# Convolution stage begins with the four tiles that stayed in SBUF, and batch 0 is convolved in halves

## The chip, the core and the metric

One core of one Trainium2 chip runs the whole program. The metric is the device time of one execution in microseconds. The kernel before took 1751.82 us as the median of 3 runs (1749.95 to 1752.38).

## What is computed

Four layers, each added to its input after a layer norm: attention a, a mixture of experts, a gated delta rule (attention b), and the same experts again, on x of 4 batches x 1024 tokens x 128 channels, all in fp32. The change touches the end of the first expert layer and the beginning of attention b. Cut to that:

```python
# end of layer 2: x = x + ffn(layernorm(x)); 2 of 8 experts per token
out = out + route[:, e:e + 1] * (h @ w2[e])
...
# begin of layer 3, on xn = layernorm(x); K = 4, pad = 2
q = l2norm(depthwise_conv_silu(silu(xn @ Wq.T + bq), conv_q, n))
k = l2norm(depthwise_conv_silu(silu(xn @ Wk.T + bk), conv_k, n))
v = depthwise_conv_silu(silu(xn @ Wv.T + bv), conv_v, n)
a = sigmoid(xn @ Wa.T + ba); bgate = sigmoid(xn @ Wb.T + bb)
```

The convolution runs along the tokens of a batch: output t takes u[t-2] to u[t+1].

## The kernel before

The program is a row of stages. Each is a block in which every engine has its own list of instructions, written out by hand with its semaphores. A block ends with a barrier: each engine drains and all meet. Then SP clears the stage's semaphores in a block of its own (`Mem.clear`, L104), which ends with a barrier too.

x lives in SBUF as `g.x`, 32 tiles (`NT`) of 128 tokens x 128 channels, 8 to a batch (`TB`). In `moe` the first `ND` = 4 tiles go through all experts densely and never leave SBUF; VectorE adds their result into `g.x` and takes their `bn_stats` there. The other 28 tiles (`NS`) are routed: their rows are stored to `scr.xd` in DRAM, scattered by expert, run in `NPASS` = 83 passes, and added back into `scr.xd` by 28 indirect scatter-adds of POOL (L1209), from `y` with the row numbers in `ids`. SP waits for all 28 (`s_back`, L1153) and, in the first expert layer (`norm_next`), then issues four loads that bring the tiles home into `g.x` (L1159), one to a batch, 256 KB for batch 0 and 512 KB for the others. The second expert layer has no such loads. The block ends behind them.

`project_conv` is the stage after. It works by batch. In it:
- VectorE: `stats(b)` waits for the load of batch b and takes `bn_stats` of its tiles. `spreads(i)` (5 small operations) and `scales(i)` (2) turn statistics into `rstd` and `nmr` for a group of tiles; there are two groups, batch 0 and the rest. Between the two, ScalarE takes the root (`roots`, L1715). `take_turned(b)` copies the two halves of the transposed batch from PSUM (L1776). `convolve(b, w)` does a whole batch of 1024 tokens of one of the three projections: one operation for tap 0 (L1783), three for the others (L1785), each waiting for the one before. The order at the start is stats(0), spreads(0), scales(0), stats(1), stats(2), take_turned(0), stats(3), spreads(1), scales(1); then for each batch convolve 0, convolve 1, take_turned of the next batch, convolve 2.
- ScalarE: `normalise(b)` writes `xn` (8 activations, L1686), `first_silu` writes `u` from the projections (L1695), `gates` (L1702), `second_silu` writes `z` and the squares (L1707, L1711). Sqrt and Silu need different tables, so a change between them has a table load. In the loop the order is normalise(b + 1), gates(b), second_silu(b, 0), second_silu(b, 1), first_silu(b + 1, 0), second_silu(b, 2), first_silu(b + 1, 1 and 2).
- PE: `turn` (8 transposes, L1640), `project` (6 products, each two fp32 passes, L1647), `gates` (L1653), and `sums` (16 products of one column, 32 passes, L1660) for the batch before. The sums of batches 1, 2 and 3 stand behind the last gates. VectorE's last act is to copy them (L1794).
- SP: stores z and the gates, and loads them again by lanes for the next stage. It begins with the load of `g.bo`.

`project(b + 1)` needs both copies of `take_turned(b + 1)`, and `convolve(b + 1, 0)` needs the first two `first_silu` of batch b + 1.

Of the kernel before, what the change touches and what calls it, by code (L numbers as in the profile page):

```python
# [16 lines left out]
P = 128  # L17
H = 16
D = P // H
B = 4  # L20
# [981 lines left out]
def moe(nc, g, ins, scr, phase, layer, norm_next, out=None):  # L1002

    with ExitStack() as ctx:  # L1004
# [55 lines left out]
        ids = m.sb("ids", [P, NS, 2], mybir.dt.uint32)  # L1060
# [6 lines left out]
        y = m.sb("y", [P, NS * P])  # L1067
# [3 lines left out]
        y_d = m.sb("y_d", [P, ND, P])  # L1071

# [68 lines left out]
        def _(sp):  # L1141
# [11 lines left out]
            sp.wait_ge(s_back, landed)  # L1153
# [413 lines left out]
def project_conv(nc, g, ins, scr, sumsq):  # L1567
# [6 lines left out]
    with ExitStack() as ctx:  # L1574
# [30 lines left out]
        s_tap = m.sem("tap")  # L1605
        s_y = m.sems("y", 3)
# [18 lines left out]
        groups = [slice(0, TB), slice(TB, NT)]  # L1625
# [8 lines left out]
        def _(pe):  # L1634
            def turn(b):
                for i in range(HB):
                    pe.wait_ge(s_xn[i], b + 1)
                    wait_used(pe, s_xnT, HB * (b - 1) + i + 1)
                    for t in range(CT):
                        mm = pe.transpose(ps_x[i][:, t * P:(t + 1) * P], xn[:, i, t, :], g.ident[:, :])  # L1640
                    mm.then_inc(s_turn[i], 1)
# [22 lines left out]
            turn(0)  # L1664
            project(0)
            gates(0)

            def body(b, last):
                if not last:
                    turn(b + 1)  # L1670
# [9 lines left out]
        def _(act):  # L1680
            def normalise(b):
                for i in range(HB):
                    wait_used(act, s_turn[i], b)
                    for t in range(CT):
                        tile = b * TB + i * CT + t
                        ins = act.activation(xn[:, i, t, :], g.x[:, bass.ds(tile, 1), :], ACT.Identity,  # L1686
                                             bias=g.nmr[:, bass.ds(tile, 1)], scale=g.rstd[:, bass.ds(tile, 1)])
                    ins.then_inc(s_xn[i], 1)
# [33 lines left out]
            normalise(0)  # L1722
            roots(1)
            act.wait_ge(s_pad, 2)
            for w in range(3):
                first_silu(0, w)

            def body(b, last):
                if not last:
                    act.wait_ge(s_ln, 2)  # L1730
# [1043 lines left out]
```

## Time and profile before

| | us |
|---|---|
| profiled execution, device time | 1749.85 |
| its span | 1748.1 |
| median of 3 runs | 1751.82 |
| busy PE / DVE / ACT / POOL | 1425.5 / 1419.6 / 1013.4 / 359.4 |
| convolution stage, first VectorE instruction to the start of the stage behind | 1017.5 to 1100.5 |

Times of the trace are microseconds from the start of the span. An engine with a small q behind its name is its queue: DMA issues, drains and semaphores are seen there. What stands in brackets behind an instruction is how long its engine was idle before it, and who released it. A granted clock of 1.00 is 2.4 GHz, one of 0.50 is 1.2 GHz. The mean grant over the run was 0.894.

### The profile page before, as it was taken

What the parts mean: (1) busy time and instruction counts of PE and PEld (TensorE: products, weight loads), DVE (VectorE), ACT (ScalarE), POOL (GpSimd) and SP (SyncE); (2) the same over time, 40 slices, a digit from 0 to 9 for tenths busy, and PEclk for the clock granted to TensorE, in tenths of its full rate; (3) what the DMA queues carried; (4) which work ended last, traced back from release to release, by engine and by line L of the source; (5) the groups of instructions that cost most, each with busy time, mean ns of one, the idle gap of its engine ahead of it and who ended that gap; (6) DMA issues with size and microseconds to landing.
All of it is one profiled execution on the core that took longest, in us unless ns stands there. A gap on an engine that the chain in (4) does not pass through costs nothing. (4 is left out here: it accounts for less than half of the span.)

```text
span 1748.1 us, 43073 instructions
## 1 busy us (share of the span) xinstructions
PE 1425.5 (82%) x16328; PEld 849.5 (49%) x16328; DVE 1419.6 (81%) x2716; ACT 1013.4 (58%) x2113; POOL 359.4 (21%) x498
## 2 busy tenths in 40 slices
PE   6699999999999999999799958883610039969997
PEld 3135555455555555546489925641100014435997
DVE  8789999889999999963756569799999989986564
ACT  6258888888888888885546658512542210024564
POOL 7600000000000000000523510000000016555045
PEclk9679999999999999999899977796575569989999
DMA  5521111111111110002121237226224110011222
GB/s 136 149 63 34 33 33 34 34 33 33 34 33 34 34 33 3 3 3 74 71 68 14 26 100 168 54 49 156 62 50 119 43 53 0 1 43 45 59 21 25
DMA packets 88285, 90.00 MB, mean 51 GB/s; under 512 B 20592, under 2 KB 71728, under 8 KB 87568
## 3 DMA queue, kind: packets, MB, share of 16 engines
q1 hardware_dynamic: 73696, 77.20, 17.4%
q0 software_dynamic: 9856, 7.81, 3.0%
q8 instruction: 132, 2.16, 0.5%
q10 hardware_dynamic: 4528, 2.23, 0.5%
q14 instruction: 73, 0.60, 0.1%
HBM read 46.42 MB, written 29.77 MB: 44 GB/s over the span
## 5 line engine op out<-in xcount | busy, mean ns | idle before, releaser
L823 DVE TENSOR_REDUCE att_negmax<-att_ps_max 128x1 f32<-128x1024 f32 x512 | 621.2, 1223 | 74.8 <-PE att_ps_max L691 46.7
L811 ACT ACTIVATE att_probs<-att_ps_prob 128x512 f32<-128x512 f32 x1024 | 556.3, 595 | 136.0 <-PE att_ps_prob L708 132.5
L691 PE MATMUL att_ps_max<-av_k_op,av_q_op 81*32 81x512 bf16 x4096 | 411.5, 394 | 12.9 <-PEq L104 9.3
L708 PE MATMUL att_ps_prob<-av_q_op,av_k_op 99*32 99x512 bf16 x4096 | 405.1, 382 | 2.6 <-DMA av_q_op<-att_nm_parts 1.0
L725 PE MATMUL att_ps_acc<-att_probs,att_vq 128*32 128x256 f32 x4096 | 312.3, 379 | 0.0
L1272 PE MATMUL moe_moe_ps_up<-moe_moe_xgT,moe_moe_wbuf 128*128 x1328 | 178.4, 278 | 0.0
L708 PEld LDWEIGHTS att_ps_prob<-av_q_op,av_k_op 99*32 99x32 bf16 x4096 | 108.6, 95 | 141.6 <-ACT att_probs L811 84.7
L691 PEld LDWEIGHTS att_ps_max<-av_k_op,av_q_op 81*32 81x32 bf16 x4096 | 110.6, 97 | 135.5 <-DVE att_negmax L823 28.0
L725 PEld LDWEIGHTS att_ps_acc<-att_probs,att_vq 128*32 128x32 f32 x4096 | 127.9, 111 | 82.1 <-issue 0.8
L1272 PEld LDWEIGHTS moe_moe_ps_up<-moe_moe_xgT,moe_moe_wbuf 128*128 128x128 f32 x1328 | 164.5, 195 | 0.2
L2519 PE MATMUL out_ps_k<-b_slots 128*128 128x512 bf16 x64 | 25.3, 395 | 148.2 <-PEq L104 140.9
L620 POOL CAST att_nm_parts<-att_nm_rows 16x128 bf16<-16x128 f32 x32 | 9.1, 285 | 628.9 <-ACT att_nm_rows L792 628.9
L2504 POOL TENSOR_TENSOR out_qS<-b_q,out_St 128x1024 f32<-128x1024 f32 x31 | 72.9, 2351 | 282.7 <-DVE out_St L2619 282.7
L2371 ACT ACTIVATE b_slots<-solve_state,solve_decay 128x32 f32<-128x32 f32 x128 | 45.0, 351 | 137.0 <-DVE solve_state L2355 137.0
L1349 ACT ACTIVATE moe_moe_gate<-moe_moe_ps_up 128x256 f32<-128x256 f32 x166 | 63.6, 383 | 91.1 <-PE moe_moe_ps_up L1272 91.0
L1542 DVE SCALAR_TENSOR_TENSOR moe_moe_y<-moe_moe_ps_y,moe_moe_xs,moe_moe_y 128x128 f32 x166 | 58.2, 351 | 57.8 <-issue 54.3
L1341 ACT ACTIVATE moe_moe_wbuf<-all_w_all 128x512 f32 x166 | 103.3, 622 | 0.5 <-issue 0.3
L1282 PE MATMUL moe_moe_ps_y<-all_w_all,moe_moe_hT 128*128 x664 | 101.6, 276 | 1.4 <-DVE moe_moe_y L1542 1.4
L1533 DVE TENSOR_TENSOR moe_moe_hT<-moe_moe_gate,moe_moe_ps_up 128x256 f32<-128x256 f32 x166 | 69.9, 421 | 38.9 <-PE moe_moe_ps_y L1282 31.3
L1282 PEld LDWEIGHTS moe_moe_ps_y<-all_w_all,moe_moe_hT 128*128 128x128 f32 x664 | 87.5, 192 | 2.2 <-issue 2.2
L2519 PEld LDWEIGHTS out_ps_k<-b_slots 128*128 128x128 bf16 x64 | 6.6, 103 | 159.3 <-issue 147.0
L2619 DVE TENSOR_TENSOR_SCAN out_St<-b_a,out_ps_k 128x1024 f32<-128x1024 f32 x31 | 70.9, 2287 | 1.1
(342 smaller groups left out, 2074.7 us busy)
## 6 DMA issues: line engine op xcount, KB each, us to landing
av_k_op<-terms_k SPq DMA_DIRECT2D x48, 216.0 KB
av_q_op<-terms_q SPq DMA_DIRECT2D x144, 72.0 KB
solve_dec_and_windows<-b_k_lane SPq DMA_DIRECT2D x16, 256.0 KB, 4.3
solve_dec_and_windows<-solve_Xw SPq DMA_DIRECT2D x16, 256.0 KB, 3.7
terms_q<-qkv_parts_q SPq DMA_DIRECT2D x8, 384.0 KB, 2.8
terms_k<-qkv_parts_k SPq DMA_DIRECT2D x8, 384.0 KB, 3.0
all_w_all<-in_f_w SPq DMA_DIRECT2D x24, 128.0 KB, 2.5
all_x<-in_a_x ACTq DMA_DIRECT2D x4, 512.0 KB, 7.5
```

The source lines that it names most:

```text
L691: mm = pe.matmul(ps_max[c * STRIP:(c + 1) * STRIP, n % 2, k * CH:(k + 1) * CH], q_op[s][0:R_ALL, qt // CT, h, at:at + STRIP], k_op[s][0:R_ ...
L708: mm = pe.matmul(ps_prob[c * STRIP:(c + 1) * STRIP, j % 2, :], k_op[s][0:R_END, h, at:at + STRIP], q_op[s][0:R_END, half, h, :], start=Tru ...
L725: mm = pe.matmul(ps_acc[half][32 * h:32 * h + 32, cols], vq[:, s % 2, kt, VW * h:VW * h + 32], probs[:, (GH * v + h) % PROBS, cols], start ...
L811: act.activation(probs[:, j % PROBS, :], ps_prob[:, j % 2, :], ACT.Exp).then_inc(s_exp, 1)
L823: dve.tensor_reduce(negmax[:, w % 2, a:a + 1], ps_max[:, n % 2, :], AX.X, ALU.max, negate=True).then_inc(s_maxed, 1)
L1272: mm = pe.matmul(ps_up[n % 3][:, i * P:(i + 1) * P], wbuf[:, n % 3, i * P:(i + 1) * P], xgT[:, bass.ds(row, P)], start=True, stop=True)
L1282: mm = pe.matmul(ps_y[n % 2][:, 0:P], hT[:, n % 3, i * P:(i + 1) * P], wall[:, bass.ds(at0 + (2 * F + i * P), P)], start=(i == 0), stop=(i ...
L1341: act.activation(wbuf[:, n % 3, :], wall[:, bass.ds(at0, 2 * F)], ACT.Copy).then_inc(s_wb, 1)
L1349: act.activation(gate[:, n % 3, :], ps_up[n % 3][:, 0:F], ACT.Silu).then_inc(s_silu, 1)
L1533: dve.tensor_tensor(hT[:, n % 3, :], gate[:, n % 3, :], ps_up[n % 3][:, F:2 * F], ALU.mult).then_inc(s_h, 1)
L2504: pool.tensor_tensor(qS[:, e % 2, :], q[:, b * S:(b + 1) * S], St[:, e % 2, :], ALU.mult).then_inc(s_qS, 1)
L2619: dve.tensor_tensor_scan(St[:, e % 2, :], a[:, tok], ps_k[e % 2][:, :], 0.0, ALU.mult, ALU.add).then_inc(s_S, 1)
```

## The change

In `moe`, SP no longer waits for the scatter-adds in the first expert layer and no longer issues the four loads. It does so at the head of its list in `project_conv`, so the block of `moe` ends without them. `y` and `ids`, which the scatter-adds still read by then, are allocated last, beyond what the next stage writes.

In `project_conv` there are three groups of scales: the four tiles that stayed, the other four of batch 0, and the rest. `turn`, `normalise` and `take_turned` work by half batches. The first half of batch 0 is normalised, turned, copied and projected ahead of all `bn_stats`. Batch 0 is projected and convolved in two halves per projection, tokens 0 to 510 and 511 to 1023 (`FIRST` = 511, as an output needs u one token ahead); all three first halves come ahead of the second ones. The later batches are convolved whole, as before.

```diff
--- in moe
 sync
             if not norm_next:
+                sp.wait_ge(s_back, landed)
                 sp.wait_ge(s_dout, 16)
-            if norm_next:
-                for b in range(B):
-                    some = slice(max(ND, b * TB), (b + 1) * TB)
-                    sp.dma_start(g.x[:, some, :], resid_tiles[:, some, :]).then_inc(g.s_home[b], 16)
--- in project_conv
-        groups = [slice(0, TB), slice(TB, NT)]
+        groups = [slice(0, ND), slice(ND, TB), slice(TB, NT)]
+        stats_of = [0, 1, B]
+        FIRST = CH - (K - 1 - LEFT)
 tensor
+            def project_half(i):
+                pe.wait_ge(s_xnT, i + 1)
+                for w in range(3):
+                    wait_used(pe, s_got, 3 * i + w - 2)
+                    pe.matmul(ps[w][:, :], g.wT[:, 4 + CHANNELS[w], :], xnT[:, i, :],
+                              start=True, stop=True).then_inc(s_mm, 1)
...
-            turn(0)
-            project(0)
+            for i in range(HB):
+                turn(0, i)
+                project_half(i)
             gates(0)
 scalar
-            normalise(0)
+            normalise(0, 0)
             roots(1)
             act.wait_ge(s_pad, 2)
             for w in range(3):
-                first_silu(0, w)
+                silu_half(w, 0)
+            act.wait_ge(s_ln, 2)
+            normalise(0, 1)
+            roots(2)
+            for w in range(3):
+                silu_half(w, 1)
 vector
+            def convolve(w, at, end):
                 by = g.conv[:, CHANNELS[w], :]
-                taps.done(dve.tensor_scalar(y[:, w, :], u[:, w, 0:S], by[:, 0:1], None, ALU.mult))
+                taps.done(dve.tensor_scalar(y[:, w, at:end], u[:, w, at:end], by[:, 0:1], None, ALU.mult))
...
+            def convolve_half(w, i):
+                dve.wait_ge(s_got, 3 * i + w + 1)
+                if i == 0:
+                    convolve(w, 0, FIRST).then_inc(s_first, 1)
+                else:
+                    dve.wait_ge(s_first, w + 1)
+                    convolve(w, FIRST, S).then_inc(s_y[w], 1)
...
-            stats(0)
             spreads(0)
             scales(0)
+            take_turned(0, 0)
+            stats(0)
+            spreads(1)
             stats(1)
+            scales(1)
             stats(2)
-            take_turned(0)
             stats(3)
-            spreads(1)
-            scales(1)
+            spreads(2)
+            convolve_half(0, 0)
+            take_turned(0, 1)
+            scales(2)
+            convolve_half(1, 0)
+            convolve_half(2, 0)
 
             def body(b, last):
-                convolve(b, 0)
-                convolve(b, 1)
-                if not last:
-                    take_turned(b + 1)
-                convolve(b, 2)
+                for w in range(3):
+                    if w == 2 and not last:
+                        for i in range(HB):
+                            take_turned(b + 1, i)
+                    if b:
+                        convolve_batch(b, w)
+                    else:
+                        convolve_half(w, 1)
 sync
+            sp.wait_ge(g.s_back, 16 * NS)
+            resid_tiles = scr.xd.rearrange("(p t) c -> p t c", p=P)
+            for b in range(B):
+                some = slice(max(ND, b * TB), (b + 1) * TB)
+                sp.dma_start(g.x[:, some, :], resid_tiles[:, some, :]).then_inc(g.s_home[b], 16)
             sp.dma_start(g.bo[:, :], ins["b_bo"].rearrange("(o c) -> o c", o=1).to_broadcast([P, P])
                          ).then_inc(g.s_bias, 16)
```

## Rows read from the trace of the kernel before

**Rows 1.** Stretch of batch 0's convolutions: length, busy us per engine, granted clock, DMA.

```profile
core 0: us, PE busy (x) PEld busy (x) DVE busy (x) ACT busy (x) POOL busy (x), PEclk, DMA share, GB/s
1030.46:1045.59 15.13, 9.99 (x24) 3.97 (x23) 14.81 (x15) 12.32 (x20) 0.00 (x0) 0.79 0.34 81
```

**Rows 2.** Timeline of the seam: start, us, engine, line, operation, [idle before].

```profile
1010.55 1.56 POOL L1209 DMA_INDIRECT rows_and_out<-moe_moe_y,moe_moe_ids  x1 [0.30 <-issue]
1013.77 1.76 SPq L1159 DMA_DIRECT2D all_x<-rows_and_out  x4
...
1017.51 0.06 DVE L1796 MEMSET conv_eps<- 128x1 f32 x1
```

**Rows 3.** End of the block of `moe`, first layer: duration ns min/median/max, start.

```profile
L1004 POOLq DRAIN  x1: 6725/6725/6725, 1010.0 to 1010.0; - x1
...
L1004 SPq DRAIN  x1: 122/122/122, 1015.6 to 1015.6; - x1
```

**Rows 4.** Timeline of POOL, second expert layer, its last scatter-add.

```profile
1741.20 1.55 POOL L1209 DMA_INDIRECT out_x<-moe_moe_y,moe_moe_ids  x1 [0.30 <-issue]
```

**Rows 5.** End of the block of `moe`, second layer, POOL's queue.

```profile
L1004 POOLq DRAIN  x1: 6699/6699/6699, 1740.7 to 1740.7; - x1
```

**Rows 6.** Timeline of the stage's start, before batch 0 is convolved.

```profile
1018.42 0.17 DVE L1757 TENSOR_TENSOR conv_msum<-all_stats 128x8 f32<-128x8 f32 x1
...
1018.74 0.20 ACT L1719 ACTIVATE conv_warm<-conv_eps 128x1 f32<-128x1 f32 x1
...
1019.19 0.30 ACT L1715 ACTIVATE conv_std<-conv_var,conv_eps 128x8 f32<-128x8 f32 x1 [0.25 <-DVE conv_var L1762]
1019.53 0.20 DVE L1767 RECIPROCAL all_rstd<-conv_std 128x8 f32<-128x8 f32 x1 [0.37 <-ACT conv_std L1715]
...
1019.85 3.18 DVE L119 BATCH_NORM_STATS2 all_stats<-all_x 128x6 f32<-128x128 f32 x16
1019.97 3.18 ACT L1686 ACTIVATE conv_xn<-all_x,all_nmr,all_rstd 128x128 f32<-128x128 f32 x8 [0.47 <-DVE all_nmr L1769]
...
1021.67 1.12 PE L1640 MATMUL conv_ps_x<-all_ident,conv_xn 128*128 128x128 f32 x4 [12.30 <-ACT conv_xn L1686]
...
1024.36 0.69 DVE L1776 COPY conv_xnT<-conv_ps_x 128x512 f32<-128x512 f32 x1 [0.73 <-PE conv_ps_x L1640]
...
1027.86 1.28 ACT L1695 ACT_TABLE_LOAD   x1
1027.88 0.30 DVE L1767 RECIPROCAL all_rstd<-conv_std 128x24 f32<-128x24 f32 x1 [0.38 <-ACT conv_std L1715]
...
1030.46 0.75 DVE L1783 TENSOR_SCALAR conv_y<-conv_u,all_conv 128x1024 f32<-128x1024 f32 x1 [2.06 <-ACT conv_u L1695]
```

**Rows 7.** Timeline between batch 0 and batch 1.

```profile
1039.71 1.28 DVE L1776 COPY conv_xnT<-conv_ps_x 128x512 f32<-128x512 f32 x2
...
1041.05 7.94 PE L1647 MATMUL conv_ps<-conv_xnT,all_wT 128*128 128x512 f32 x12 [3.80 <-DVE conv_xnT L1776]
...
1044.87 0.69 ACT L1695 ACTIVATE conv_u<-conv_ps,all_bias_qkv 128x512 f32<-128x512 f32 x1 [0.96 <-PE conv_ps L1647]
```

**Rows 8.** VectorE by line and shape, 1010 to 1100: busy us, mean ns | idle before.

```profile
L1785 DVE SCALAR_TENSOR_TENSOR conv_y<-conv_u,all_conv,conv_y 128x1024 f32<-128x1024 f32 x36 | 46.2, 1284 | 1.3
L1783 DVE TENSOR_SCALAR conv_y<-conv_u,all_conv 128x1024 f32<-128x1024 f32 x12 | 9.0, 748 | 2.1 <-ACT conv_u L1695 2.1
```

**Rows 9.** Timeline of PE from batch 2 to the end of the stage, VectorE's last copy.

```profile
1056.18 7.41 PE L1647 MATMUL conv_ps<-conv_xnT,all_wT 128*128 128x512 f32 x12 [2.69 <-DVE conv_xnT L1776]
...
1065.37 3.73 PE L1660 MATMUL conv_ps_s<-all_ones,conv_sq 128*128 128x1 f32 x32
...
1081.23 18.41 PE L1660 MATMUL conv_ps_s<-all_ones,conv_sq 128*128 128x1 f32 x96
...
1099.67 0.22 DVE L1794 COPY b_sumsq<-conv_ps_s 128x64 f32<-128x64 f32 x1 [9.91 <-PE conv_ps_s L1660]
```

**Rows 10.** One microsecond in PE's last block, columns as in Rows 1.

```profile
1084.00:1085.00 1.00, 1.00 (x7) 1.00 (x6) 1.00 (x1) 0.00 (x0) 0.00 (x0) 0.50 0.94 231
```

**Rows 11.** Loads of `g.x` (L1159), the four issues, time to landing.

```profile
DMA to landing us min/median/max: 2.8/5.0/6.5
```

More of the change, by code:

```diff
@@ L1059, in moe @@
         slot = m.sb("slot", [P, NS], mybir.dt.uint32)
-        ids = m.sb("ids", [P, NS, 2], mybir.dt.uint32)
         xs = m.sb("xs", [P, NS, ROW])
@@ L1071, in moe @@
         y_d = m.sb("y_d", [P, ND, P])
+        y = m.sb("y", [P, NS * P])
+        ids = m.sb("ids", [P, NS, 2], mybir.dt.uint32)
         ps_p = m.ps("ps_p", [P, CH])
@@ L1605, in project_conv @@
         s_tap = m.sem("tap")
+        s_first = m.sem("first_half")
         s_y = m.sems("y", 3)
@@ L1634, in _, with turn @@
         def _(pe):
[L1635 to L1641, printed above, removed]
+            def turn(b, i):
+                pe.wait_ge(s_xn[i], b + 1)
+                wait_used(pe, s_xnT, HB * (b - 1) + i + 1)
+                for t in range(CT):
+                    mm = pe.transpose(ps_x[i][:, t * P:(t + 1) * P], xn[:, i, t, :], g.ident[:, :])
+                mm.then_inc(s_turn[i], 1)
+            def project_half(i):
[4 more added lines that the diff above has]
+                              start=True, stop=True).then_inc(s_mm, 1)
             def project(b):
@@ L1669, in body @@
                 if not last:
[L1670 to L1671 removed]
+                    for i in range(HB):
+                        turn(b + 1, i)
                     project(b + 1)
@@ L1680, in _, with normalise, silu_half @@
         def _(act):
[L1681 to L1688, printed above, removed]
+            def normalise(b, i):
+                wait_used(act, s_turn[i], b)
+                for t in range(CT):
+                    tile = b * TB + i * CT + t
+                    ins = act.activation(xn[:, i, t, :], g.x[:, bass.ds(tile, 1), :], ACT.Identity,
+                                         bias=g.nmr[:, bass.ds(tile, 1)], scale=g.rstd[:, bass.ds(tile, 1)])
+                ins.then_inc(s_xn[i], 1)
+            def silu_half(w, i):
+                act.wait_ge(s_mm, 3 * i + w + 1)
+                act.activation(u[:, w, LEFT + i * CH:LEFT + (i + 1) * CH], ps[w][:, :],
+                               ACT.Silu, bias=g.bias_qkv[:, CHANNELS[w]:CHANNELS[w] + 1]).then_inc(s_got, 1)
             def first_silu(b, w):
@@ L1725, in _ @@
             for w in range(3):
-                first_silu(0, w)
+                silu_half(w, 0)
[4 more added lines that the diff above has]
+                silu_half(w, 1)
             def body(b, last):
                 if not last:
-                    act.wait_ge(s_ln, 2)
-                    normalise(b + 1)
+                    act.wait_ge(s_ln, 3)
+                    for i in range(HB):
+                        normalise(b + 1, i)
                 gates(b)
@@ L1755, in spreads @@
                 c, st = groups[i], g.stats
-                dve.wait_ge(s_stats, B if i else 1)
+                wait_used(dve, s_stats, stats_of[i])
                 dve.tensor_tensor(msum[:, c], st[:, c, 1], st[:, c, 4], ALU.add)
```

28 lines of the change are left out of this document (13 added, 15 removed).

## The prediction, made before the changed kernel was run

> **What bounds the kernel now.** The change acts on one seam, between the end of the first expert layer (`moe`) and the start of `project_conv`, so I read that seam and the stage behind it. First the busy time by stretch [rows 1]: while batch 0 is convolved VectorE is busy 14.81 of 15.13 us, PE 9.99 and ScalarE 12.32. The next two batches have such a row each, with as little idle time, so from 1030.46 on VectorE sets the pace and every microsecond by which it comes later is handed on. At the far end PE closes the stage: its 96 passes of `sums` run back to back from 1081.23 and VectorE waits 9.91 us for them before its last copy at 1099.67 [rows 9]. But that block stands behind `project(3)`, which stands behind the copies that VectorE makes for batch 3. So VectorE's schedule still sets the end, by way of PE.
>
> Then the seam in time order [rows 2]. The last scatter-add ends on POOL at 1012.11 (1010.55 + 1.56). SP sees all of them landed and issues the four loads of `g.x` from 1013.77 to 1015.53. The new stage starts at 1017.5. It looks as if the loads held the stage up. The source view of the block's end says otherwise [rows 3]: SP's drain is over at 1015.7 (1015.6 + 0.12), while POOL's begins at 1010.0, lasts 6.725 us and ends at 1016.7. All engines meet at this barrier, and the last to come is POOL, by 1.0 us. The stage starts 0.7 us after that.
>
> **Does the new stage start sooner?** Taking `wait_ge(s_back)` and four DMA issues off SP lets SP arrive earlier; it was not the last. What must be known is whether POOL's 6.7 us have to do with the loads. The second expert layer is the same code without them: its last scatter-add ends at 1742.75 [rows 4] and POOL's drain ends at 1747.4 [rows 5], 4.65 us later. In the first layer it is 1016.73 - 1012.11 = 4.62 us. The tail is the same with and without 1.8 MB of loads in flight, so I take it as POOL's own, and the start of the stage as unmoved: gain 0. The bounds are 0 and, if nothing of the tail were left, -4.6 us.
>
> So in the kernel before, the loads ran under a drain that had to be waited for anyway: batch 0 (its first four tiles stay, 256 KB come) landed 2.8 us after its issue, ahead of 1017.5 [rows 11]. In the changed kernel they are issued at 1017.5, and are hidden beneath other work there: the first tile that needs them is asked for some 5.8 us into the stage, against 2.8 us to landing; the last ones, up to 6.5 us from an issue that ends 1.8 us in, are asked for only after 11 us. The same SP queue then issues the load of `g.bo` 1.8 us later, which nothing needs before the output stage. Cost 0 either way.
>
> **What VectorE does between the stage's start and the copies for batch 1.** Both kernels do the 28 `bn_stats` (about 0.2 us each: 16 in 3.18 [rows 6]), two copies of `ps_x` for batch 0 and two for batch 1. I count differences. Before, the first `convolve` begins at 1030.46, and the copies for batch 1 begin two whole convolutions later, at 1039.71 [rows 6, 7].
>
> *A third group of scales.* `groups` has three parts instead of two, so one more `spreads` (1018.42 to 1019.19, 0.77 us) and one more `scales` (1019.53 to about 1019.93, 0.40) [rows 6]: +1.17 us. The fixed cost of small instructions makes up nearly all of it, so narrower groups save nothing.
>
> *Idle time.* Before, VectorE waits 0.37 + 0.73 + 0.38 + 2.06 = 3.54 us in this stretch [rows 6]. After: `spreads(0)` needs no load and is over 0.9 us in, but ScalarE's table load and warm-up end 1.5 us in (1018.94) as they did before, the root takes 0.30, so VectorE waits 0.95. Then its next order is `take_turned(0, 0)`, placed ahead of all `bn_stats`. That waits for four normalisations and four transposes: from the reciprocal to ScalarE's start 0.44, from there to PE's first transpose 1.70, the transposes 1.12 at the lower clock, 0.04 to the copy [rows 6]. The reciprocal starts at 1.84, the copy at 5.14, and of this 0.40 is work: 2.90 us idle, with nothing put under it. Later waits I find covered: `convolve_half(0, 0)` starts about 13.5 us in, its data since 9.8; the second copy's transposes end at about 14.9 and VectorE comes at 16.2. Sum 3.85 against 3.54: +0.31 us. The 2.06 us that halving was to remove are given back at the top.
>
> *Batch 0 in halves.* Ahead of the copies for batch 1 now stand five half convolutions (three first halves, two second ones) instead of two whole ones. A whole one is one 0.748 us and three 1.284 us instructions [rows 8], 4.63 us from start to start (1030.46, and 9.25 for two to 1039.71). An instruction of 8 elements costs 0.17 [rows 6]; on the line through that and 1024 elements, 512 cost 0.73 (three-operand) and 0.46 (first tap). Half: 0.46 + 3 x 0.73, and the same small gaps, 2.7 us. Bounds: 2.3 (exactly half) and 3.0 (first tap no faster per element than the others, 0.73). Five times 2.7 less 9.25: +4.25 us, from +2.3 to +5.7. Part of this is overhead (six halves cost 16.2 us, three whole ones 13.9); the rest, 1.9, is work moved ahead of the copies, which would come back if VectorE could use the time behind them. It can't, see the next part.
> The halves have 511 and 513 elements. The Trainium skill, "VectorE: DVE Perf Modes", "What auto-detection actually checks", says that a one-source fp32 operation keeps its double rate if source and destination have the same count, odd or even. No odd length stands in this trace. By that rule the first tap stays near 0.46; without it the five would cost 1.35 us more.
>
> *A new stall behind the copies.* Before, from the end of the copies (1040.99) to the second `conv_u` of batch 1 (1044.87 + 0.69 = 1045.56) is 4.57 us: four PE passes at the lower clock and two activations [rows 7]. In that time VectorE had a whole third convolution, 4.63 us, and went straight on at 1045.59. Now only a half of 2.7 us stands there, so VectorE waits 1.9 us. In other words, the end of batch 0 no longer matters: the next batch starts 4.6 us after the copies in both kernels, and the shift at the copies is the shift of the stage. If PE ran at its full clock here, u would still come late, since ScalarE has two second activations and two squares of batch 0 (4.3 us) to do ahead of it; that would save 0.9 us at most.
>
> *Off the path.* ScalarE switches tables twice more (1.28 us each [rows 6]): the first beside VectorE's statistics, the second pair ends about 16.6 us in, ahead of the first product of the second half (19). `project_half` does the passes of `project` in another order. `normalise(1)` ends at about 26, its transposes by 27.4; VectorE asks at 28.5, slack 1.1 us. Moving `y` and `ids` in `moe` changes addresses only, 0. The added waits on `s_first` stand behind VectorE's own earlier work, 0.
>
> **The sum.** 1.17 + 0.31 + 4.25 = 5.7 us later at the copies for batch 1, and 0 gained at the barrier. The profiled run took 1749.85 us (span 1748.1, 1.75 around it): 1755.6. The median of the runs shown is 1751.82, 1.97 above the profiled one, so as a median 1757.5, +0.33%.
>
> **What the clock may add.** While batch 0 is convolved the mean grant is 0.79, so part of each `project` runs at 1.2 GHz; its 12 passes took 7.41 us for batch 2 and 7.94 for batch 1 [rows 1, 7, 9]. And `sums` has its last 96 passes at 192 ns each (18.41 us), at the lower clock from 1084 on [rows 10], where the 32 of the first batch took 117 (3.73 us) [rows 9]. A shift of some us can move where the clock changes: about 1 us either way at the stage's end, and as much over later stages.
>
> **Rivals.** (a) *POOL's tail is not its own*: it waits for something that goes away with the loads, and the stage starts up to 4.6 us sooner. For it: SP, the only other late comer, is freed, and the change counts on it. Against: 4.62 and 4.65 us in the two layers [rows 2 to 5]. It would give 1757.5 - 4.6 = 1752.9, no change; from 2.2 us sooner on, the result is within 0.2%. (b) *The last sums keep 2.4 GHz*: 96 x 75 ns = 7.2 us off PE's last block, 1750.3 at best. Against: by 1084, under 3 us into the block, the grant is 0.50 [rows 10], and nothing in the change alters what PE does ahead of it; a part (1 to 2 us) is possible. (c) *The halves cost more*: first tap at the slow rate (+1.35), and one of the thin slacks above breaks (1.1 us); 1757.5 + 2.5 = 1760.0. (d) *The halves cost only half*: -1.9, 1755.6; still slower.
>
> **How the numbers follow.** Forecast with (d) and the clock's small moves, 0.74; (c) 0.12; (a) 0.10; (b) 0.04. I call a difference under 0.2% (3.5 us) no change, about what the runs can tell apart. Slower: the forecast and (c), and little else, 0.86; same 0.12, nearly all of it (a) and (b); faster 0.02, where (a) and part of (b) meet. The range goes from 1753.5 (halves cheap and 2 us of clock gain, or half of (a)) to 1761.0 ((c) with 1 us of clock).
>
> **What the next profile would show.** The start of the stage: the first VectorE instruction about 0.7 us behind POOL's drain, and the drain's end 4.6 us behind the last scatter-add, SP's now far ahead. VectorE idle for 2.9 us ahead of the first copy. In each half one first tap near 0.46 us and three more near 0.73. The batch 1 copies ending near 29.2 us into the stage instead of 23.5, and then 1.9 us idle ahead of the first tap of batch 1. Stages behind shifted as a block. I am wrong if the drain shrinks, if `project(1)` follows the copies by less than before, or if the stall is not there and VectorE runs through.

## The result, and the profile after

| | before | after |
|---|---|---|
| median of the runs compared, us | 1752.34 (7 runs) | 1760.13 (7 runs, 1756.91 to 1761.03) |
| ratio, 95% interval | | 1.0042 [1.0033, 1.0052] |
| profiled execution / its span, us | 1749.85 / 1748.1 | 1757.82 / 1756.1 |
| stage's start to first tap of batch 1 | 28.08 | 33.56 |
| stage's start to the last copy (`b_sumsq`) | 82.16 | 85.45 |
| last copy to the end of the span | 648.43 | 650.53 |

The changed kernel is slower by 0.42%: 7.4 us by the ratio, 7.8 by the medians. The forecast was 5.7 us. Engine totals hardly help. The page of the changed kernel, its spans and busy times:

```profile
span 1756.1 us, 43089 instructions
PE 1427.6 (81%) x16319; PEld 852.8 (49%) x16328; DVE 1423.4 (81%) x2735; ACT 1016.1 (58%) x2116; POOL 358.4 (20%) x498
```

VectorE has 19 instructions and 3.8 us of busy time more, in 8 us of span: the rest is waiting, and the seam must be read again. First the end of the block of `moe` in the changed kernel (duration in ns, start; POOL of the first layer, then SP of both layers, the first at 900.2):

```profile
L1004 POOLq DRAIN  x1: 6730/6730/6730, 1012.6 to 1012.6; - x1
...
L1004 SPq DRAIN  x2: 7/64/122, 900.2 to 1752.7; - x2
```

Then its timeline from the last scatter-add to the first taps of batch 1:

```profile
1013.16 1.56 POOL L1205 DMA_INDIRECT rows_and_out<-moe_moe_y,moe_moe_ids  x1 [0.30 <-issue]
1020.05 1.76 SPq L1880 DMA_DIRECT2D all_x<-rows_and_out  x4
1020.12 0.06 DVE L1823 MEMSET conv_eps<- 128x1 f32 x1 [7.53 <-PEq L104]
...
1021.77 0.18 DVE L1783 RECIPROCAL all_rstd<-conv_std 128x4 f32<-128x4 f32 x1 [0.94 <-ACT conv_std L1725]
...
1025.04 0.69 DVE L1791 COPY conv_xnT<-conv_ps_x 128x512 f32<-128x512 f32 x1 [2.89 <-PE conv_ps_x L1638]
...
1032.98 0.48 DVE L1797 TENSOR_SCALAR conv_y<-conv_u,all_conv 128x511 f32<-128x511 f32 x1
1033.50 2.32 DVE L1799 SCALAR_TENSOR_TENSOR conv_y<-conv_u,all_conv,conv_y 128x511 f32<-128x511 f32 x3
...
1042.28 0.48 DVE L1797 TENSOR_SCALAR conv_y<-conv_u,all_conv 128x513 f32<-128x513 f32 x1
...
1047.81 1.28 DVE L1791 COPY conv_xnT<-conv_ps_x 128x512 f32<-128x512 f32 x2
1049.15 8.33 PE L1652 MATMUL conv_ps<-conv_xnT,all_wT 128*128 128x512 f32 x12 [2.90 <-DVE conv_xnT L1791]
...
1052.96 0.69 ACT L1705 ACTIVATE conv_u<-conv_ps,all_bias_qkv 128x512 f32<-128x512 f32 x1 [0.96 <-PE conv_ps L1652]
1053.68 0.76 DVE L1797 TENSOR_SCALAR conv_y<-conv_u,all_conv 128x1024 f32<-128x1024 f32 x1 [1.83 <-ACT conv_u L1705]
```

The reader is to see four things. SP now drains at 900.2, more than 100 us ahead, and the stage starts where POOL lets it: POOL's drain ends at 1019.33 (1012.6 + 6.73), 4.61 us behind the last scatter-add's end (1014.72), as in [rows 2 to 5]. VectorE stands idle for 2.89 us ahead of the very first copy. Five halves stand ahead of the copies for batch 1. And behind these copies there is a stall of 1.83 us where the kernel before had none.

At the far end, PE's last blocks and what follows in the solving stage, the changed kernel:

```profile
1073.47 3.73 PE L1665 MATMUL conv_ps_s<-all_ones,conv_sq 128*128 128x1 f32 x32
...
1088.55 16.98 PE L1665 MATMUL conv_ps_s<-all_ones,conv_sq 128*128 128x1 f32 x96
...
1105.57 0.23 DVE L1821 COPY b_sumsq<-conv_ps_s 128x64 f32<-128x64 f32 x1 [7.77 <-PE conv_ps_s L1665]
...
1144.46 1.22 DVE L2280 TENSOR_TENSOR b_slots<-b_a,solve_M 128x1024 f32<-128x1024 f32 x1 [1.99 <-PE solve_ps_M L2205]
```

and one place of the kernel before to set beside the last line:

```profile
1136.85 1.23 DVE L2239 TENSOR_TENSOR b_slots<-b_a,solve_M 128x1024 f32<-128x1024 f32 x1 [0.31 <-PE solve_ps_M L2164]
```

**Where the 8.0 us between the two spans lie.** The same instruction is later, by the two timelines: 2.61 us at the last scatter-add (1013.16 against 1010.55), in code that is the same in both; 2.61 + 5.48 = 8.09 at the first tap of batch 1; 5.90 at the last copy (1105.57 against 1099.67), since PE's last block starts 4.71 us later in its stage and not 5.48 (1088.55 - 1020.12 against 1081.23 - 1017.51), and its 96 passes took 16.98 us instead of 18.41 [rows 9]; 7.6 behind the wait of 1.99 us at 1144, which was 0.31 in the kernel before; and 8.0 at the end. Only the 5.48 us at the seam lie in code that the edit changes. The rest, up and down by 0.8 to 2.6 us at a time, comes about in code that is the same in both; whether the edit has a part in it, by shifting what follows, this pair of traces can't say.

### The profile page after: what moved, and what is told of

Read it like the earlier page. It is cut to its first block and busy times, and to the rows that moved or that the text cites. A ratio compares the mean times of both kernels' runs of the same rounds, so it can differ in the third digit from the quotient of the medians.

```text
span 1756.1 us, 43089 instructions
## 1 busy us (share of the span) xinstructions
PE 1427.6 (81%) x16319; PEld 852.8 (49%) x16328; DVE 1423.4 (81%) x2735; ACT 1016.1 (58%) x2116; POOL 358.4 (20%) x498
```

## The experiments

Landmarks of all runs, us from their own stage's start (the first instruction of VectorE), and the times. Each ratio is to runs of the kernel before that were made beside that kernel: their median was 1752.34 for the changed kernel, 1752.62 for e1 to e4, 1751.76 for e5 to e8 and 1751.62 for e9 to e11. So the ratios can be set beside each other, the medians only within such a group.

```
kernel             tap of b.1  last copy  rest of span   median    ratio to before [95%]
before                28.08      82.16      648.43      1752.34
after                 33.56      85.45      650.53      1760.13    1.0042 [1.0033, 1.0052]
e1_move_only          31.25      85.33      648.97      1754.53    1.0016 [1.0006, 1.0026]
e2_halves_only        33.23      89.54      650.06      1759.99    1.0040 [1.0026, 1.0054]
e3_stats_first        32.37      88.69      648.44      1757.39    1.0033 [1.0020, 1.0047]
e4_copies_early       32.52      88.87      651.93      1757.89    1.0029 [1.0019, 1.0039]
e5_four_more          28.01      81.18      650.12      1755.72    one run
e6_one_less           33.54      87.64      652.52      1758.79    one run
e7_warm_ahead         27.45      81.54      648.86      1753.86    1.0009 [1.0000, 1.0017]
e8_sums_split         28.08      78.77      650.95      1750.06    0.9990 [0.9981, 0.9998]
e9_ahead_split        27.70      78.37      651.13      1750.33    0.9990 [0.9981, 0.9999]
e10_all               25.39      76.02      653.55      1748.87    0.9984 [0.9974, 0.9993]
e11_changed_again     33.25      89.56      650.31      1759.41    1.0040 [1.0027, 1.0054]
```

From the last add of `moe` to the stage's start every one of them takes 7.52 to 7.53 us, except e5 (9.63) and e6 (5.58).

### One part at a time

**e1_move_only**: the kernel before, with only the wait and the loads moved (and `y` and `ids` allocated last, as in the change).

```diff
 sync, moe
-            sp.wait_ge(s_back, landed)
             if not norm_next:
+                sp.wait_ge(s_back, landed)
...
-            if norm_next: (the four loads of g.x)
 sync, project_conv
+            sp.wait_ge(g.s_back, 16 * NS)
+            (the four loads of g.x, ahead of the load of g.bo)
```

> The kernel before, with one part of the change: SP's wait for the scatter-adds and its four loads stand at the head of project_conv, y and ids are allocated last; batch 0 and the groups as before. Theory (POOL's drain sets the barrier): the stage's first VectorE instruction stays 7.5 us behind VectorE's last add in the expert layer, and stats(0) then waits 2.8 us for its load, so batch 1's first tap comes about 30.9 us after the stage's start (28.1 before), total +2.8 us. Rival (SP's loads held the barrier up): the stage starts 1 to 4.6 us sooner behind that last add, total between -1.8 and +1.8 us.

The trace of e1, POOL's drain at the block's end, and VectorE's timeline:

```profile
L1004 POOLq DRAIN  x1: 6730/6730/6730, 1010.9 to 1010.9; - x1
```
```profile
1018.40 0.06 DVE L1792 MEMSET conv_eps<- 128x1 f32 x1 [7.53 <-PEq L104]
...
1021.58 0.87 DVE L119 BATCH_NORM_STATS2 all_stats<-all_x 128x6 f32<-128x128 f32 x4 [3.12 <-DMA all_x<-rows_and_out]
```

POOL's drain is as long as it was, so the move buys nothing at the barrier; and without the new order of the stage VectorE waits 3.12 us for batch 0's tiles: +3.17 at the tap, 1.0016 in all. Rival (a) falls.

**e2_halves_only**: the changed kernel, with the wait and the loads put back at the end of `moe`.

```diff
 sync, moe
+            sp.wait_ge(s_back, landed)
             if not norm_next:
-                sp.wait_ge(s_back, landed)
...
+            if norm_next: (the four loads of g.x)
 sync, project_conv
-            sp.wait_ge(g.s_back, 16 * NS)
-            (the four loads of g.x)
```

> The changed kernel with the loads back in the expert layer, so only the groups, the early first half and the convolution in halves are left. Theory: the loads are hidden in both places once the first half comes first, so this is the changed kernel again: batch 1's first tap 33.6 us after the stage's start, total +5.5 us against before, within 1 us of the changed kernel. Rival (the late loads cost something in the changed kernel): 1 us or more shorter than 33.6.

33.23 at the tap, 33.56 in the changed kernel; 1.0040 against 1.0042. The halves and the new order account for the loss, within the noise. With them the loads are hidden in either place. The 0.33 us between the taps is the stall behind the copies, 1.51 us here instead of 1.83: the 12 passes of `project(1)` took 6.89 us instead of 8.33.

### The terms of the sum

**e3_stats_first** takes the 2.9 us of idle time: the first copy goes behind the statistics of batch 0.

```diff
 vector, from the changed kernel
             scales(0)
-            take_turned(0, 0)
             stats(0)
             spreads(1)
+            take_turned(0, 0)
```

> The changed kernel with VectorE's stats(0) and spreads(1) ahead of take_turned(0, 0), in the 2.9 us in which it waits for the first half's transposes. Theory (that idle time is on the path): batch 1's first tap comes 1.2 to 1.65 us sooner, 32.0 to 32.4 us after the stage's start instead of 33.6, and VectorE's wait ahead of the first copy falls from 2.9 to about 0.6 us. Rival (what comes after is bound by PE or ScalarE, so the work only moves): 33.6 as it was.

VectorE's timeline of e3:

```profile
1020.90 0.87 DVE L119 BATCH_NORM_STATS2 all_stats<-all_x 128x6 f32<-128x128 f32 x4 [0.81 <-DMA all_x<-rows_and_out]
...
1022.98 0.69 DVE L1791 COPY conv_xnT<-conv_ps_x 128x512 f32<-128x512 f32 x1 [0.46 <-PE conv_ps_x L1638]
```

The idle time ahead of the first copy falls from 2.89 to 0.46 us, but 0.81 comes back as a wait for the load, and the root of the last group is then waited for, too (0.22): 32.37 at the tap, 1.2 us less than in the profile of the changed kernel and 0.9 less than in its second one (33.25, e11 below). The stall was there and was paid for, and 0.9 to 1.2 of its 2.89 us could be filled with other work. With this order the loads' late start shows for the first time. In the whole time the gain is within the noise: 1.0033 [1.0020, 1.0047] against 1.0042 [1.0033, 1.0052].

**e4_copies_early** takes the stall behind the copies: they go ahead of the second half of projection 1, so that two halves stand behind them.

```diff
 vector, from the changed kernel
-                    if w == 2 and not last:
+                    if w == (2 if b else 1) and not last:
 scalar
+                if not b:
+                    first_silu(b + 1, 0)   # ahead of second_silu(b, 1)
```

> The changed kernel with the copies for batch 1 put one half convolution earlier on VectorE (two halves behind them instead of one), and first_silu(1, 0) ahead of the second silu of projection 1 on ScalarE. Theory (the 1.8 us stall ahead of batch 1 is the 4.6 us from copies to u, less the work behind the copies): the stall is gone, but the copies now wait about 1.2 us for batch 1's transposes, so the first tap of batch 1 comes 0.6 us sooner, 33.0 us after the stage's start. Rival (the stall comes from something else): the stall stays at 1.8 us and the time is longer by the new wait, 34.8.

VectorE's timeline of e4:

```profile
1044.18 0.69 DVE L1793 COPY conv_xnT<-conv_ps_x 128x512 f32<-128x512 f32 x1 [0.79 <-PE conv_ps_x L1638]
...
1050.32 0.75 DVE L1799 TENSOR_SCALAR conv_y<-conv_u,all_conv 128x1024 f32<-128x1024 f32 x1
```

The tap of batch 1 has no idle time in front of it any more. The copies come one half (2.76 us) earlier and wait 0.79 us for the transposes: the slack of `turn` of batch 1 is used up, which was 2.0 us (2.76 - 0.79) where the prediction had 1.1. The tap moves by 1.04 us (I had expected 0.6), not by 1.83. What is left against the kernel before, 4.4 us, is work and idle time ahead of the copies.

### What sets the barrier

**e5_four_more**: the kernel before with four more transfers on SP behind the loads, of 64 KB each, to a scratch that nobody reads. **e6_one_less**: the changed kernel with one scatter-add less at the end; the last 128 rows lack the experts' part.

```diff
 e5, sync, moe, behind the loads
+                for i in range(4):
+                    sp.dma_start(scr.pad[i], g.ones[:, :]).then_inc(g.s_pad, 16)
 e6, gpsimd, moe
-            for t in range(NS):
+            for t in range(NS - 1 if norm_next else NS):
```

> The kernel before with four more DMA issues on SP behind the four loads (64 KB each, to a scratch tensor, waited for in the next stage). SP then comes to the barrier about 1.75 us later than before, at some 5.3 us behind the last scatter-add's end instead of 3.6, POOL's drain ending 4.6 us behind it. Theory (POOL's drain was last, by 1.0 us): the stage starts only 0.7 us later, 8.2 us behind VectorE's last add instead of 7.5. Rival (SP was last): 1.75 us later, 9.3.

> The changed kernel without the last of the 28 scatter-adds of the first expert layer (its 128 rows lack what the experts add). POOL's last issue ends 1.86 us sooner. Theory: its drain ends 4.6 us behind the 27th, and the stage starts 1.86 us sooner, 5.7 us behind VectorE's last add instead of 7.5. Rival (the drain's length, not its last issue, is what is fixed, or another engine holds the barrier): 7.5 as before.

The trace of e5, drains and timeline:

```profile
L1004 POOLq DRAIN  x1: 6728/6728/6728, 1013.1 to 1013.1; - x1
...
L1004 SPq DRAIN  x1: 122/122/122, 1021.8 to 1021.8; - x1
```
```profile
1018.73 3.05 SPq L1161 DMA_DIRECT2D pad<-all_ones  x4
...
1022.63 0.10 POOL L1631 MEMSET conv_u<- 128x6 f32 x1 [7.43 <-POOLq L104]
```

The trace of e6:

```profile
L1004 POOLq DRAIN  x1: 6357/6357/6357, 1009.7 to 1009.7; - x1
```
```profile
1009.96 1.56 POOL L1205 DMA_INDIRECT rows_and_out<-moe_moe_y,moe_moe_ids  x1 [1.12 <-DVE moe_moe_y L1538]
...
1016.84 0.06 DVE L1823 MEMSET conv_eps<- 128x1 f32 x1 [5.58 <-PEq L104]
```

In e5 the stage starts 9.63 us behind the last add, and neither of my two numbers came (8.2 with POOL last before, 9.3 with SP last): the four issues took 3.05 us, more than the 1.75 that I had taken from the loads' row. SP now comes last: its drain ends at 1021.92, POOL's at 1019.83. Worked out again with these 3.05 us, SP comes 3.1 us later behind the last scatter-add than in the kernel before (6.7 against 3.6), and the stage starts 2.11 us later. So the first 1.0 us of SP's delay is free, the slack that [rows 3] show; had SP been last before, all 3.1 would show. In e6 the last scatter-add ends at 1011.52, POOL's drain at 1016.06, again 4.54 us behind, and the stage starts 1.94 us sooner against the last add. So POOL comes to the barrier 4.5 to 4.65 us behind the end of its last scatter-add in all these traces, and freeing SP, which came 1.0 us earlier, could save nothing. What POOL does in that time no row shows.

### Can the idle time at the stage's start be had in another way?

VectorE's 2.06 us wait ahead of the first tap [rows 6] was what halving was good for. These kernels keep whole convolutions.

**e7_warm_ahead**, from the kernel before: PE does products whose results nobody reads, at the end of `moe` (7 of them), ahead of the first transposes (4), between them (1) and behind (1), to have the higher clock at `project(0)`; ScalarE does one `first_silu` ahead of `roots(1)`, and VectorE `scales(1)` behind the first convolution.

```diff
 tensor
+            keep_busy(4)             # products of g.x with g.wT, not used
-            turn(0)
+            turn(0, keep_busy)
+            keep_busy(1)
             project(0)
 scalar
             normalise(0)
+            first_silu(0, 0)
             roots(1)
-            for w in range(3):
-                first_silu(0, w)
+            first_silu(0, 1)
+            first_silu(0, 2)
 vector
-            scales(1)                # now behind convolve(0, 0)
```

> The kernel before, with other means against the same idle time: PE does 7 products of no use behind its last ones in the expert layer (under POOL's drain) and 6 more between the first transposes, so that it has 2.4 GHz there; ScalarE does first_silu(0, 0) ahead of the second root, and VectorE scales(1) behind the first convolution. Theory: the first convolution starts 2.9 us sooner (10.0 us after the stage's start instead of 12.95), 0.5 us goes to the scales now behind it, batch 1's first tap comes 25.7 us after the stage's start instead of 28.1: total -2.4 us. Rival (PE's clock doesn't hold, or u for batch 1 comes too late): 28.1, no change.

The trace of e7, timeline, and one microsecond of the windows (columns as in [rows 1]):

```profile
1019.37 5.37 PE L1671 MATMUL conv_ps<-all_x,all_wT 128*128 128x512 f32 x8 [2.11 <-PEq L104]
...
1028.74 1.28 ACT L1707 ACT_TABLE_LOAD   x1 [3.71 <-PE conv_ps L1652]
...
1031.34 0.75 DVE L1796 TENSOR_SCALAR conv_y<-conv_u,all_conv 128x1024 f32<-128x1024 f32 x1 [1.70 <-ACT conv_u L1707]
```
```profile
1022.00:1023.00 1.00, 1.00 (x3) 0.37 (x2) 1.00 (x7) 1.00 (x3) 0.00 (x0) 0.50 0.44 156
```

Here I was wrong: 27.45 at the tap, a gain of 0.6 us where I had worked out 2.4, and none in all. Two reasons stand in the rows. The 8 passes ahead of the transposes took 5.37 us, part of them at the lower clock (0.50 at 1022), and held the transposes up. And the table load for Silu did not move: it stands behind the wait for the products, with 3.71 us idle in front of it.

**e8_sums_split**, from the kernel before: the two halves of `sums(b - 1)`, 16 passes each, go ahead of `project(b + 1)` and behind `gates(b + 1)`, so that 80 passes are left at the end instead of 96.

```diff
 tensor
-            def sums(b):
+            def sums(b, ws=(0, 1)):
 ...
                     turn(b + 1)
+                    if b:
+                        sums(b - 1, (0,))
                     project(b + 1)
                     gates(b + 1)
-                if b:
+                    if b:
+                        sums(b - 1, (1,))
+                else:
                     sums(b - 1)
```

> The kernel before, with 16 of the 32 passes of sums(b - 1) moved ahead of project(b + 1), into PE's idle time behind the transposes. Theory (PE's last block sets the stage's end, so only its length behind the last project counts): 80 passes instead of 96 stand at the end, the stage ends 3.1 us sooner at 192 ns each, total -2 to -3 us. Rival (VectorE's schedule sets the end in another way than by PE, or the early passes delay project): no change, or up to 1 us slower.

PE's timeline of e8:

```profile
1054.44 1.84 PE L1660 MATMUL conv_ps_s<-all_ones,conv_sq 128*128 128x1 f32 x16
...
1082.33 14.97 PE L1660 MATMUL conv_ps_s<-all_ones,conv_sq 128*128 128x1 f32 x80
```

The stage ends 3.4 us sooner (3.1 expected), the kernel 1.7 (2 to 3 expected). What e10 shows below is where the other half goes.

**e9_ahead_split** is e8 with e7's order of ScalarE and VectorE, no products of no use, and one activation of a single column that makes the Silu table load early.

```diff
 scalar, from e8
+            act.activation(warm[:, :], eps[:, :], ACT.Silu)
+            first_silu(0, 0)
             roots(1)
```

> The kernel before with sums split as in the last run, first_silu(0, 0) ahead of the second root (scales(1) behind the first convolution), and one activation of no use ahead of its wait, so that the Silu table is loaded while ScalarE is idle. PE as before. Theory (both gains are on the path and add): first convolution 12.1 us after the stage's start (12.95 before), less 0.43 for the scales now behind it: batch 1's first tap at 27.7 (28.1), stage's end 3.8 us sooner, total -2.5 to -4 us. Rival (the split's gain was the state of PE's clock): total within 1 us of before.

Tap at 27.70, 0.4 us sooner than before; the stage's end 3.8 us sooner than before and 0.4 sooner than e8's, both as expected. The whole kernel gains 1.3 us and not 2.5 to 4, and is no faster than e8 (0.9990 both).

**e10_all** is e9 with the products of no use again, but 8 at the end of `moe` and 3 (not 4) ahead of the transposes.

> As the run before, and PE kept busy with 8 products under POOL's drain and 5 around the first transposes. Theory: the table load no longer stands between products and u, so the first convolution comes 10.3 us after the stage's start, batch 1's first tap at 25.9 (28.1 before), the stage's end 5.5 us sooner, total -4 to -5.5 us. Rival (the products of no use delay the transposes as much as the clock gives back): first tap of batch 1 at 27.5, total as without them.

The trace of e10, timeline of the stage:

```profile
1017.10 2.81 PE L1672 MATMUL conv_ps<-all_x,all_wT 128*128 128x512 f32 x6 [1.25 <-PEq L104]
...
1022.79 1.28 ACT L1739 ACT_TABLE_LOAD   x1
...
1027.01 0.75 DVE L1801 TENSOR_SCALAR conv_y<-conv_u,all_conv 128x1024 f32<-128x1024 f32 x1 [0.36 <-ACT conv_u L1711]
...
1077.79 15.32 PE L1665 MATMUL conv_ps_s<-all_ones,conv_sq 128*128 128x1 f32 x80
...
1093.15 0.23 DVE L1812 COPY b_sumsq<-conv_ps_s 128x64 f32<-128x64 f32 x1 [6.47 <-PE conv_ps_s L1665]
```

The products run at the higher clock (6 passes in 2.81 us), and it stays for `project(0)` (a grant of 1.00 in 1024 to 1029, where the kernel before has 0.57 in 1023 to 1030); with the table load under the normalisation as well, the wait ahead of the first tap falls from 2.06 to 0.36 us; the tap of batch 1 comes 2.7 us sooner, the last copy 6.1 us. e9 has all of this but the products, so they are worth 2.3 us at the tap and 1.5 in the median (1748.87 against 1750.33); the intervals of the two ratios overlap. The kernel gains 2.8 us, 0.9984 [0.9974, 0.9993]: the lowest ratio of this study, ahead of both kernels, though by less than the 4 to 5.5 us that I expected and less than the 0.2% that I call a difference for a single comparison. The trace of e10 shows who takes the rest, in the stage behind:

```profile
1096.41 2.14 POOL L2156 COPY b_q<-b_k_lane 128x512 f32<-128x512 f32 x2 [79.08 <-DMA b_k_lane<-delta_k]
...
1098.59 3.50 DVE L2238 TENSOR_TENSOR b_slots<-b_q 128x512 f32<-128x512 f32 x3 [2.76 <-POOL b_q L2156]
...
1122.04 0.69 DVE L2258 TENSOR_TENSOR b_slots<-b_a,solve_M 128x512 f32<-128x512 f32 x1 [2.05 <-PE solve_ps_M L2183]
...
1135.31 1.23 DVE L2258 TENSOR_TENSOR b_slots<-b_a,solve_M 128x1024 f32<-128x1024 f32 x1 [1.99 <-PE solve_ps_M L2183]
```

Its VectorE is 7.2 us ahead of the kernel before at the first reciprocal of the solving stage. Then it waits 2.76 us for k to come back from DRAM, which the kernel before, with its copy at 1099.67, never had to do: 4.3 us ahead. A little (0.6 us) is won again, and then two blocks of PE run at the lower clock in part: 30 passes in 6.60 us and 25 in 6.38, at a grant of 0.68 in 1116 to 1120 and in 1132 to 1136, where the kernel before has 29 in 4.70 and 25 in 4.69, at 1.00 in 1120 to 1128 and 1132 to 1140. Each makes VectorE wait 1.7 us longer (2.05 after 0.37, 1.99 after 0.31): 1.5 us ahead, and 1.4 at the end of the span. So in this pair of traces the gain was given back at three places, of which one is a real new bound (the load of k) and two go with the clock. e8 lost its other half in the same stage: 1.9 us to the same load, and 1.7 to the second of the two waits, 1.99 us there too.

### What the rest of the 7.4 us is

**e11_changed_again** is the changed kernel once more, to see what of its trace stays.

> The changed kernel once more, beside the others on one chip. Theory (5.5 us are fixed by the order of the stage, the rest is where PE's clock changes): batch 1's first tap again 33.2 to 33.6 us after the stage's start, the last copy 85 to 90 us after it, total 5.5 to 8 us above before. Rival (the stage explains 5.5 and no more): total +5.5 within 1 us.

PE and VectorE's copies in the timeline of e11:

```profile
1073.17 4.93 PE L1665 MATMUL conv_ps_s<-all_ones,conv_sq 128*128 128x1 f32 x32
1077.96 1.95 PE L1638 MATMUL conv_ps_x<-all_ident,conv_xn 128*128 128x128 f32 x8
...
1079.09 0.69 DVE L1791 COPY conv_xnT<-conv_ps_x 128x512 f32<-128x512 f32 x1 [1.83 <-PE conv_ps_x L1638]
...
1090.36 18.69 PE L1665 MATMUL conv_ps_s<-all_ones,conv_sq 128*128 128x1 f32 x96
...
1109.09 0.23 DVE L1821 COPY b_sumsq<-conv_ps_s 128x64 f32<-128x64 f32 x1 [9.89 <-PE conv_ps_s L1665]
```

and the same copies in the first profile of the changed kernel:

```profile
1078.02 1.28 DVE L1791 COPY conv_xnT<-conv_ps_x 128x512 f32<-128x512 f32 x2
```

The seam repeats: 33.25 at the tap against 33.56. The stage's end doesn't: 89.56 against 85.45. In e11 the 32 passes of the first sums took 4.93 us instead of 3.73, and the eight transposes of batch 3 behind them 1.95 instead of 1.07; the granted clock was 0.50 from 1076 to 1080, and 0.87 in the first profile. So VectorE waits for these transposes ahead of its copies, 1.83 and then 0.16 us, where it had no wait at all in the first profile and in the kernel before. That wait is nearly all of the 2.2 us by which the last copy of e11 (7.40 behind that of the kernel before) lags more than its tap (5.17). The last 96 passes took 18.69 us, close to the 18.41 of the kernel before; the 16.98 of the first profile were the favourable case.

The same wait of 2.0 us stands in e2, e3 and e4, and their last copies lag as much (in e3 and e4 6.53 after 4.29 and 6.71 after 4.44). It doesn't stand in e6 (5.48 after 5.46), which has the halves too, nor in e1 (3.17 after 3.17), with whole convolutions; but e5, whose stage is that of the kernel before, has it. So it is not tied to the halves, though four of the six profiles with halves have it.

How much of the 7.4 us this explains stays open. In e11 7.40 us at the last copy is the same number by chance: its span is 11.3 us longer than that of the kernel before (1759.4 against 1748.1), 2.0 of them ahead of the stage, 7.4 in it and 1.9 behind. And the seven times of the changed kernel fall in two groups, three from 1756.91 to 1757.82 with a mean grant of 0.892 to 0.894, and four from 1760.13 to 1761.03 with 0.890 to 0.891; its first profile is of the lower group. The 5.5 us of the seam are shown; that the remaining 1.9 are PE's clock is likely from this, and not shown.

## Why the prediction held, and where its sizes were off

The forecast of 1757.5 us stood 2.6 us under the median; 0.5 of this is that it started from a median of 1751.82 for the kernel before, which over seven runs is 1752.34. Direction and main mechanism were those of the runs, and the sum at the seam came within 0.2 us. That is closer than its terms were: one was 0.54 us too dear and one 0.30 too cheap. By its steps:

| step | forecast | measured |
|---|---|---|
| POOL's drain behind the last scatter-add; stage's start | 4.6; unmoved | 4.61; unmoved (7.52 us from the last add in both); shown by e1, e5, e6 |
| idle ahead of the first reciprocal and copy | 0.95 + 2.90 | 0.94 + 2.89 |
| third group and all idle time ahead of the copies, less that of before | +1.48 | +0.94 |
| a half, start to start; five less two whole ones | 2.7; +4.25 | 2.76; +4.55 |
| first tap of a half, other taps | 0.46; 0.73 | 0.48; 0.75 |
| end of the copies for batch 1, from the stage's start | 29.2 | 28.97 |
| stall behind them | 1.9 | 1.83 |
| sum at the seam | +5.7 | +5.48 |
| clock, at the stage's end and later | about 1 either way at each | -2.2 to +2.2 at the end; +1.7 in one block of the stage behind |

*The third group* was dearer in the sum than on the chip. Its two parts took 0.63 us (1026.54 to 1027.17) and 0.28 (1028.72 to 1029.00) where I had 0.77 and 0.40. I had counted each to the end of its last instruction; where VectorE has other work behind it, the next instruction starts some 0.08 us before that end (the part that ends at 1027.25 is followed at 1027.17). The remaining difference is gaps and overlaps of 0.1 us or less.

*The halves* show where the fixed cost lies. VectorE by line and shape, changed kernel, 1010 to 1110:

```profile
L1799 DVE SCALAR_TENSOR_TENSOR conv_y<-conv_u,all_conv,conv_y 128x1024 f32<-128x1024 f32 x27 | 34.7, 1285 | 1.0
L1799 DVE SCALAR_TENSOR_TENSOR conv_y<-conv_u,all_conv,conv_y 128x513 f32<-128x513 f32 x9 | 6.8, 753 | 0.3
...
L1797 DVE TENSOR_SCALAR conv_y<-conv_u,all_conv 128x1024 f32<-128x1024 f32 x9 | 6.7, 749 | 1.8 <-ACT conv_u L1705 1.8
...
L1797 DVE TENSOR_SCALAR conv_y<-conv_u,all_conv 128x511 f32<-128x511 f32 x3 | 1.4, 480 | 0.0
```

Two halves of a first tap take 0.96 us where the whole takes 0.75, two of another tap 1.50 where it takes 1.29: 0.2 us lost per cut. The first tap of 511 elements runs at the same rate per element as the one of 1024, and so does that of 513: 513 elements less take 0.27 us off it, where they take 0.53 off another tap. The Trainium skill, "VectorE: DVE Perf Modes", "What auto-detection actually checks", says that equal counts keep the double rate, odd ones too; the trace agrees, with 480 ns for both. That took away the larger part of rival (c); the slacks in its other part held too (that of `turn` for batch 1, 1.1 us in the prediction, was 2.0).

*The clock* is the term that was mis-sized: "about 1 us either way at the stage's end, and as much over later stages". The 96 passes took 16.98 and 18.69 us and the 32 before them 3.73 and 4.93, in two runs of this one kernel. The second also made VectorE wait 2.0 us ahead of the copies for batch 3, so at that place PE set the pace, where the prediction had VectorE set it throughout. And the forecast that the stages behind would shift as a block did not hold: the wait of 0.31 us in the solving stage of the kernel before is 1.99 in the changed one. Over the 13 profiles it is 0.30 or 0.31 in four (the kernel before, e1, e3, e7) and 1.99 or 2.00 in the other nine. The runs show steps of 1.2 to 2.0 us, several of them, where I had allowed one of 1 us. Rival (b), that the last sums keep the higher clock, came in part: 1.4 us in the profiled run and nothing in e2 and e11. One bound of the range was also worked out wrongly: half of (a) gives 1755.2, not 1753.5, which only cheap halves with 2 us of clock reach.

The claim that the end of batch 0 no longer matters, since the next batch starts 4.6 us behind the copies in both kernels, held to 0.01 us in this pair of traces (from the copies' end to the end of the second `u`: 4.56, and 4.57 before). It moves with PE's clock: in e11 the 12 passes of `project(1)` took 6.90 us instead of 8.33 and the distance is 4.25. e4 shows its other limit: with the copies earlier, the next wait is PE's transposes.

## What to carry to other kernels

Before a wait is taken off one engine, read when each engine arrives at the barrier: SP's wait for the scatter-adds looked like the bound, and POOL was 1.0 us later on its own account. Cutting an operation of this size into halves costs 0.2 us per instruction, and it delays whatever stands behind the halves. By this sum it can pay only where the engine was idle for longer than that, and where the order behind the cut gives the next batch as much cover as it had; no run here shows a case that pays. Where the wait at the front is a table load and a slow block of PE, moving these (e10) took 1.7 us off the wait and 2.7 off the tap at no cost to VectorE, where cutting the work added 5.5 to it. In the whole time even e10, with the sums split as well, gains only 0.16%.

## What the runs showed that I had not expected

- The end of a block whose last work on POOL is indirect scatter-adds lies 4.54 to 4.65 us behind the end of the last one's issue, in five places of four kernels, with 1.8 MB of loads in flight or with none.
- A table load, which no line of the kernel asks for, can stand behind the semaphore wait of the activation that needs it: in e7 it came after 3.71 us of idle time, when the products were there. One dummy activation of 128x1 ahead of that wait put it at 1022.79 in e10, with no idle time.
- Issues on SP differ: 1.76 us for the four loads of `g.x` (0.44 each), 3.05 us for four stores of 64 KB from SBUF (0.76 each, e5).
- The time up to the last scatter-add, the same code everywhere but for e6, differs by up to 3.5 us between profiled runs (the last scatter-add ends at 1011.73 in e10, at 1015.20 in e5). A single pair of traces can't tell 0.2% of this kernel. The tap of batch 1, counted from its stage's own start, can: it repeats within 0.1 us where the stage is that of the kernel before (28.08, 28.08, 28.01) and within 0.4 with the halves (33.23 to 33.56). The last copy can't (85.45 and 89.56 for one kernel).

**Left open.** What moves the places at which PE's clock falls from one run of a kernel to the next: but for the products of e7 and e10, which raise it for `project(0)`, nothing in these runs controls it. How much of the loss beyond the seam's 5.5 us it makes. And what POOL does in its 4.6 us.
